# One 64-column product per image in place of two half-width ones in the first layer's slot inputs, and the turned logits of four image pairs in one wide product

**Profiler page.** How to read it: one execution, slowest core, us unless ns; L and a number is a source line. 1 busy time by engine, 2 the same in 40 slices (tenths; PEclk the granted TensorE clock), 3 DMA queues, 4 the chain that set the end, 5 groups by cost and what they waited for, 6 DMA issues and landing times.

```text
span 982.2 us, 18929 instructions
## 1 busy us (share of the span) xinstructions
PE 789.0 (80%) x6600; PEld 454.4 (46%) x6600; DVE 554.1 (56%) x1517; ACT 372.3 (38%) x791; POOL 118.7 (12%) x146
## 2 busy tenths in 40 slices
PE   5989999889687975549889897543599989989992
PEld 3667777764333332326667666211233333333331
DVE  5666464511101011058586857688587767848785
ACT  0431313113202110014433343233477667857770
POOL 0030221312122100030111010133100000000002
PEclk9977777559979798759798989765599999989996
DMA  8511000008999999790000000551300000000001
GB/s 302 234 38 38 1 1 1 2 11 352 423 426 423 405 424 425 148 117 5 1 2 1 0 1 1 148 74 35 90 1 2 2 1 1 1 2 1 1 1 38
DMA packets 25022, 102.66 MB, mean 105 GB/s; under 512 B 3551, under 2 KB 14755, under 8 KB 20723
## 3 DMA queue, kind: packets, MB, share of 16 engines
q1 hardware_dynamic: 23894, 98.37, 29.6%
q0 software_dynamic: 1056, 3.44, 0.9%
HBM read 93.08 MB, written 5.07 MB: 100 GB/s over the span
## 4 chain that ended last, share of the span: by engine, by line
PE 59%; DVE 17%; DMA 12%; issue 6%; ACT 2%; POOL 1%; DVEq 0%; SPq 0%; POOLq 0%; ACTq 0%
DMA stream<-in_fc_dram 12%; PE P L1630 8%; PE P L1605 8%; PE P L1614 7%; PE P L349 6%; PE P L421 3%; PE P L775 3%; PE P L392 3%; PE P L1203 2%; PE P L1113 2%; PE P L405 2%; PE P L1623 2%; PE P L374 2%; DVE work L1745 2%; DVE work L585 1%
## 5 line engine op out<-in xcount | busy, mean ns | idle before, releaser
L1772 DVE TENSOR_TENSOR work<-work,P 128x396 f32<-128x396 f32 x384 | 192.9, 561 | 65.7 <-PE P L1614 45.5
L1701 ACT ACTIVATE work<-P 128x396 f32<-128x396 f32 x384 | 178.4, 500 | 57.4 <-PE P L1605 54.7
L1605 PE MATMUL P<-stream 99*128 x384 | 129.4, 340 | 12.3 <-ACT work L1701 10.6
L1614 PE MATMUL P<-early,middle 96*128 x384 | 129.8, 339 | 0.6 <-DVE work L1772 0.6
L1630 PE MATMUL P<-work 128*32 128x396 f32 x768 | 84.5, 508 | 0.0
L1605 PEld LDWEIGHTS P<-stream 99*128 99x128 bf16 x384 | 37.8, 98 | 100.7 <-ACT work L1701 54.4
L802 ACT ACTIVATE work<-P 128x768 f32<-128x768 f32 x16 | 13.0, 811 | 154.4 <-PE P L757 154.4
L817 DVE COPY work<-P 128x768 f32<-128x768 f32 x16 | 15.3, 957 | 96.3 <-PE P L765 96.3
L496 ACT ACTIVATE work<-work 101x444 f32<-101x444 f32 x48 | 28.1, 585 | 107.0 <-DVE work L491 107.0
L590 POOL TENSOR_SCALAR work<-work 101x4 f32<-101x4 f32 x12 | 2.8, 229 | 507.2 <-DVE work L580 507.2
L1614 PEld LDWEIGHTS P<-early,middle 96*128 96x128 bf16 x384 | 37.9, 99 | 35.4 <-DVE work L1772 17.4
(11 more groups left out here) (226 smaller groups left out, 1310.3 us busy)
## 6 DMA issues: line engine op xcount, KB each, us to landing
stream<-in_fc_dram SPq DMA_DIRECT2D x16, 2304.0 KB
stream<-in_fc_dram SPq DMA_DIRECT2D x16, 1536.0 KB, 18.5
stream<-in_fc_dram SPq DMA_DIRECT2D x16, 768.0 KB, 19.9
early<-stream SPq DMA_DIRECT2D x36, 99.0 KB, 2.3
early<-in_patches_dram SPq DMA_DIRECT2D x4, 888.0 KB, 5.2
stream<-w_dram SPq DMA_DIRECT2D x6, 512.0 KB
work<-in_w_dram SPq DMA_DIRECT2D x1, 2048.0 KB, 8.1
stream<-z_dram SPq DMA_DIRECT2D x6, 297.0 KB, 10.0
```

The source lines that it names most:

```text
L1605: pe.matmul(P[:, n % 3, 0:TC], w1s[:, seg, i * 128:(i + 1) * 128], zs[:, seg, ds(it * TC, TC)], start=True, stop=True).then_inc(s_u1, 1)
L1614: pe.matmul(P[:, 3 + n % 3, 0:TC], gate_sel[:, c, :], ws[:, 2 * seg + hh, ds(it * TC, TC)], start=True, stop=True).then_inc(s_bc, 1)
L1701: act.activation(act_out[:, n % 4, :], P[:, n % 3, 0:TC], ACT.Gelu_apprx_tanh).then_inc(s_ua, 1)
L1772: dve.tensor_tensor(gated[:, n % 8, :], act_out[:, n % 4, :], P[:, 3 + n % 3, 0:TC], ALU.mult).then_inc(s_ug, 1)
```

**Old kernel.**

- median of 3 runs: 984.77 us (983.34 to 991.55)
- profiled execution: its own time: 984.07 us
- its span, first to last instruction: 982.2 us
- mean granted TensorE clock: 0.838
- PE busy: 789.0 us (80%), 6600 records
- PE weight loads busy: 454.4 us (46%)
- DVE busy: 554.1 us (56%)
- ACT busy: 372.3 us (38%)
- POOL busy: 118.7 us (12%)
- first layer up to the last slot inputs: 0 to 214.4 us
- slots' expert stage: 214.4 us to about 406 us

**Computes.**

```
xn  = rms_norm(h) * norm_weight              # (32, 37, 192)
tok = l2_normalize(xn)
logits     = sl @ tok.T                      # (32, 64 slots, 37 tokens)
dispatch_w = softmax(logits, over tokens)
combine_w  = softmax(logits, over slots)
y = einsum('btd,bst->bsd', xn, dispatch_w)   # slot inputs, 192 numbers each
y = gelu(einsum('sio,bsi->bso', fc1, y) + b1);  y = einsum(..., fc2, y) + b2
out = einsum('bsd,bst->btd', y, combine_w)
```

**Modification.** In `logits`, the turned logits of all four pairs come in one product for each image e and half kc: 148 columns (4 x 37) in place of four products of 37. The loop over pairs is gone, so that the image is now the outer loop.

In `slot_inputs`, `xn_pair` now has every short feature twice, at columns 2r and 2r+1, with no zeros (POOL's copy writes 512 elements per row in place of 256, and DVE's clearing at the start is dropped). One product for each image, with all 64 slots, gives the short rows of all slots on both partitions of a pair. `y_short` is twice as large, `take_y` copies 64 columns per image in place of 32, and `stage` picks the slots of a and applies the same mask as before. Nothing else is different.

```diff
-        y_short = tenant(early, 128, PC * QB * T + PC * D + KH + SLOTS * B, [SLOTS // 2, B])
+        y_short = tenant(early, 128, PC * QB * T + PC * D + KH + SLOTS * B, [SLOTS, B])
...
-        xn_pair = tenant(work, 128, shared + 2 * QB * H_STRIDE + 2 * QT, [QP, 130])
+        xn_pair = tenant(work, 128, shared + 2 * QB * H_STRIDE + 2 * QT, [QP, 128])
...
-                                   y_short[:, ds(it * GS + u * (GS // 2), GS // 2), :].rearrange("p s b -> p (s b)"),
+                                   y_short[:, ds(it * 2 * GS + u * GS + a * (GS // 2), GS // 2), :].rearrange("p s b -> p (s b)"),
...
-            dve.memset(xn_pair[:, :, :], 0.0).then_inc(s_consts, 1)
...
-                for j in range(QP):
-                    for e in range(2):
-                        for kc in range(2):
-                            mm = pe.matmul(P[64 * e:64 * e + SLOTS, 7, QP * SLOTS + j * T:QP * SLOTS + (j + 1) * T], slots_t[:, kc, :],
-                                           tok_t[:, j, kc, 64 * e:64 * e + T],
-                                           start=(kc == 0), stop=(kc == 1), skip_group_check=True)
+                for e in range(2):
+                    for kc in range(2):
+                        mm = pe.matmul(P[64 * e:64 * e + SLOTS, 7, QP * SLOTS:QP * SLOTS + QP * T], slots_t[:, kc, :],
+                                       tok_t[:, :, kc, 64 * e:64 * e + T],
+                                       start=(kc == 0), stop=(kc == 1), skip_group_check=True)
...
-                        at = QP * SLOTS + j * (SLOTS // 2)
-                        for a in range(2):
-
-                            mm = pe.matmul(P[:, y_bank(e), at:at + SLOTS // 2], xn_pair[rows, j, 1 - a:129 - a],
-                                           disp[rows, j, :].rearrange("t (g a s) -> t a g s", a=2, s=2)[:, a],
-                                           start=(a == 0), stop=(a == 1), skip_group_check=True)
+                        at = (QP + j) * SLOTS
+                        mm = pe.matmul(P[:, y_bank(e), at:at + SLOTS], xn_pair[rows, j, :], disp[rows, j, :],
+                                       start=True, stop=True, skip_group_check=True)
...
-            for y, at, n in ((y_tall, 0, SLOTS), (y_short, QP * SLOTS, SLOTS // 2)):
+            for y, at, n in ((y_tall, 0, SLOTS), (y_short, QP * SLOTS, SLOTS)):
...
-                pool.tensor_copy(xn_pair[0:ROWS, :, 1:129].rearrange("p j (r a) -> p j r a", a=2)[:, :, :, 0],
-                                 xn_q[q % 2][0:ROWS, :, 128:D]).then_inc(s_xp, 1)
+                pool.tensor_copy(xn_pair[0:ROWS, :, :].rearrange("p j (r a) -> p j r a", a=2),
+                                 spread(xn_q[q % 2][0:ROWS, :, 128:D], 3, 2)).then_inc(s_xp, 1)
```

More of the change, by code:

```diff
@@ L1098, in prep_pool @@
             pool.wait_ge(s_slot, 1)
-            pool.wait_ge(s_consts, 6)
+            pool.wait_ge(s_consts, 5)
             pool.tensor_scalar(slot_n[:, 1:2], slot_n[:, 0:1], TINY, None, ALU.max).then_inc(s_prep_pool, 1)
@@ L1122, in l0_pe @@
             pe.wait_ge(s_prep_misc, PREP_MISC)
-            pe.wait_ge(s_consts, 6)
+            pe.wait_ge(s_consts, 5)
             def front(q):
@@ L1412, in l0_act @@
             act.wait_ge(s_prep_misc, PREP_MISC)
-            act.wait_ge(s_consts, 6)
+            act.wait_ge(s_consts, 5)
             def front(q):
```

**Forecast.** PE was taken to bound most of the first layer's routing, weight transfers the experts' stage. Slot inputs 11.7 and turned logits 2.7 gave 14.4 us off 984.07, so 969.7, plus 0.70 for the median: 970.4, range 961.5 to 978.5.

**Outcome.** Run time went down by 1.3%.

The changed kernel took 972.36 us in the median of four runs (967.77 to 977.63), the kernel before 984.98 beside it (983.34 to 991.55): a ratio of 0.9874, 95% interval 0.9832 to 0.9916. That is 12.6 us less by the medians; 970.4 was forecast. The four runs stand in two groups, 967.77 and 968.14, and 976.57 and 977.63, and the median lies in the gap between them. The ratios in this text leave out runs over 1.5% above the fastest of their kernel, so they need not equal those of the medians. The profiled execution took 967.77 us, its span is 966.0.

What follows compares the result with a forecast made beforehand.

Steps and rivals of the forecast that it cites:

- The slot inputs: First layer's slot inputs, all four quads: 64 fewer records, 2.56 + 2.56 + 3.2 + 3.38 = 11.7 us saved.
- twice the columns cost between nothing and 0.01 us: Slot inputs: a 64-column record takes at most 0.01 us longer than a 32-column one; the stationary operand sets the pace.
- C: Third of four places with slot inputs in the first layer, low clock: 3.2 us saved in place of 3.38.
- The tokens at C: Last quad's tokens, from POOL, are ready about when ACT's copies are, near 189.0 us, leaving 3.2 us saved.
- D: Fourth place in the first layer, low clock: 3.38 us from slot inputs and 0.75 from turned logits count in full.
- A and B: First two places, slot inputs: image 0 at the full clock, image 1 at the low; 2.56 us saved each.
- the rival with the high level: Full clock holds through slot inputs of A and B, and into L349: 9 us more saved, 961.5; chance 0.12.
- The turned logits: Turned logits, four places: the two images overlap, saving 0.75 us at A, B and D, 0.49 at C; 2.7 in all.
- What is added: Larger copies: ACT +0.17 us, POOL at most +0.41; covered by other work or already counted at C.
- the price that doesn't follow the clock: Slot inputs: a weight load costs the same at either clock; 6.8 us saved, total 974.6; chance 0.03.
- That stage neither fills nor swallows time won ahead of it: Experts' stage, bound by weight transfers: what the first layer ends earlier, the transfers start earlier.
- a lost high stretch: One stretch at the full clock is lost: PE's share of about 8 us doubles, total 978; chance 0.12.

Runs made afterwards that it cites:

- short_twice: The changed kernel with each 64-column short product of the slot inputs issued twice; 986.15 us against 982.87, ratio 1.0107.
- slots_only: The changed kernel's slot inputs with the turned logits of the kernel before; 975.93 us against 984.06 for the kernel before, ratio 0.9888.
- change_again: The changed kernel measured once more without any edit; 970.44 us, ratio 0.9866 to the kernel before.
- logits_only: The kernel before with only the turned logits of the change; 984.91 us against 984.06, ratio 1.0018.
- wide_inside: The changed kernel with the image as inner loop in the wide turned logits (half, then image); 967.94 us, a single run.
- images_inside: The changed kernel with the two images alternating in the slot inputs, same 32 records a quad; 967.78 us, ratio 0.9856 to the kernel before.
- images_inside_2: The same kernel as images_inside, measured again on another chip; 959.36 us, ratio 0.9714 to the kernel before.

**Why the prediction was right.**

**The slot inputs.** The step "twice the columns cost between nothing and 0.01 us" was right: 0.21 us a record in the change (1.72 us for eight) and in short_twice (3.43 for sixteen). C was put at 3.2 us and gave 10.51 - 7.42 = 3.1; D at 3.38 and gave 9.59 - 6.27 = 3.3. The tokens at C came out as foreseen, level with ACT's copies: L1371 began at 179.93, L1151 at 180.49, still released by ACT (timeline of the changed kernel):

```profile
179.93 1.19 DVE L1371 TENSOR_SCALAR work<-work 101x192 f32<-101x192 f32 x4 [1.19 <-POOL work L1483]
...
180.49 1.58 PE L1151 MATMUL P<-ident,work 101*96 101x101 f32 x8 [1.12 <-ACT early L1270]
```

The rule of the Trainium skill ("TensorE: Matmul & The Clock Gate", LDWEIGHTS), one price at either clock, would have made this an estimated 6.8 us. The time of slots_only, 11.0 us by the ratio and 8.1 by the medians, speaks against it only weakly; the pace does, 0.21 us at the low clock and 0.11 at the full one in the changed kernel too.

**A and B** were put at 2.56 each and went from 6.66 to 3.32 and from 7.23 to 3.33. The rest over 2.56 is the level, which held through both blocks. That is the first half of the rival with the high level, and it was priced too high: 1.6 us counts 16 remaining records as low, but at A eight of them, image 1's L1197, were at the full clock already in the kernel before (0.50 us for five at 96.39), and 0.78 us came. Its second half, L349 at the full clock and 9 us in all, came only in part (a part of L349, 5.87 us), and a longer low stretch at C stood against it. In the whole first layer the profiled run won 15.8 us, change_again 19.5, for 14.4 in the sum; the mean clock from 60 us to the end of that layer was 0.67 before, 0.69 and 0.71 in these two, within the few hundredths that the prediction allowed.

**The turned logits** were sized at 0.75 and 0.49 us and gave 0.69 and, between equal clocks, 0.41 (0.67 us at the full clock in change_again), 2.5 in all for 2.7. In the first trace C's block was at the low clock after the change, 1.19 us for 1.08, so there the term gave 1.9. The row they were taken from, L392, was the right one, and the overlap is shown three times (the change, logits_only, wide_inside). But the term doesn't show in the time of logits_only, so that it reached the end is argued, not shown. The rule of the Trainium skill that matmuls start and end in program order (same page, Packing small matmuls) would have made the block an estimated 1.65 us; it took 1.19. One reading beside it was off: 7.53 us for L349 at A ends at the full clock, so its low pace is 8.14 / 16 = 0.509 us and not 0.471, which makes the overlap in L392 only clearer.

**What is added** cost nothing: ACT's staging had 0.9 us of cover left at D; POOL's copy took 0.604 us for 0.413. The dropped clearing bought nothing, as expected: the first logits began at 71.09 us for 70.59.

**The number.** 970.4 against 972.36 is in part luck. The first four runs of the change stand in two groups 9 us apart, 970.4 lies between them as the median does, and the repeat had 970.44 with runs from 962.85 to 980.04. What is shown is the size of the blocks, and a gain of 8 to 19 us by the intervals of the two sets. One total of a rival is miscounted: the price that doesn't follow the clock gives 970.4 + 11.7 - 6.8 = 975.3 and not 974.6, so it lies above the 974.9 under which its 0.02 was counted.

**Where a step failed.** "That stage neither fills nor swallows time won ahead of it" is wrong at its end. The transfers do shift with the first layer, but the last group's products come behind the last weights, and cost their low or their full pace. images_inside and images_inside_2 are one kernel; the second came 5.9 us earlier into the stage, and both began layer 1 at 393.4. Its last group began 5.1 us earlier, so the transfers had kept nearly all of the lead; the three groups of products then took 8.2 us for 4.2. The chain of the first, then of the second, at the end of the stage:

```profile
375.47 1.48 PE P L744 x4
...
378.38 1.33 PE P L757 x16
```

```profile
370.38 2.85 PE P L744 x4
...
375.95 2.60 PE P L757 x16
```

So the level at its end is most of what makes the stage 200 or 206 us long. The width of the forecast was put down to the clock in the first layer alone; layer 1 (slots_only, 9 us) and the experts' end (up to 6) belong to it as well. It was wide enough, but for a smaller reason than there is. The prediction gave a lost high stretch about 8 us; that size was about right, the place was not foreseen.

**What stays open.** Why the level rises or falls where it does in a given run. PE was busy throughout 112 to 125 us in the changed kernel at a clock of 0.51, and the same code in the same order had either level in different traces.

**What to carry to other kernels.**

When the moving side is short, count the stationary operands: in this kernel 32 or 64 columns behind one load of 128 columns cost the same, 0.21 us at the low clock, so an operand that serves twice the columns saves a load, even if it is made of duplicated data that a later mask throws half away. Then look at whether neighbours in the queue use different partitions or output columns: alternating them took a block from 6.3 to 3.7 us with the same records, nearly as much as removing a third of the records had (9.6 to 6.3), though at C the next wait took it back. Size a gain by its own block in the trace, and look at where the run was before the edited place: a kernel's median moved by 8 us between two sets without an edit, and a first result of 11 us shrank to 2.

**What the runs showed of the hardware that was not expected.**

- Two streams of records on different partitions (0 to 36 and 64 to 100), alternating, run at 0.115 us a record at the low clock, against 0.21 in turn; both write all 128 output partitions.
- Where a block of one image's records follows a block of the other's, records of the second start between the last ones of the first (L1195 at 95.37, L1199 at 95.42), so not in program order.
- Two streams that write partitions 0 to 63 and 64 to 127 run side by side even when they come as blocks of four records (1.19 us for eight of 148 columns); as blocks of sixteen of 37 columns they do not (3.16 us for 32, for 1.88 alternating). Whether the length of the blocks or the columns decide isn't shown.
- PE busy at 38.8 of 40 us had a granted clock of 0.61 in layer 1 of one run, where the like stretch of the kernel before, with PE busy 36.0 of 40, had 0.87. The stage took 211 us for 202.
